# Identity matmuls into an idle PSUM bank, in the waits of TensorE in the first routing and in the last tail

## The chip, the cores and the metric

The kernel runs on one core of a Trainium2 chip. The metric is the device time of one execution in microseconds (us). The engines are TensorE (PE in the profile; its weight loads are PEld), VectorE (DVE), ScalarE (ACT), GpSimd (POOL) and SyncE (SP, which issues the DMAs).

## The reference

Four layers, each added to its input, on an activation of 32 sequences x 64 tokens x 128 features, with a context of the same shape:

```python
x = x + _L0_xattn_ref(_layernorm(x), ctx, ctx)    # r = 0.9 r + ctx*ctx along the tokens; out = q * r
x = x + _L0_ffn_ref(_layernorm(x), ...)           # soft mixture of 8 experts, 64 slots each
x = x + _L1_xattn_ref(_layernorm(x), ctx, ctx, ...)   # 16 heads of 8, learned temperature
x = x + _L1_ffn_ref(_layernorm(x), ...)           # layernorm, dequantised 128->512->128, silu
```

The soft mixture is where most of the work lies:

```python
logits   = einsum('bnd,esd->bnes', rmsnorm(x), rmsnorm(slot_embeds))
dispatch = softmax(logits, over the tokens n)
combine  = softmax(logits, over the 512 slots)
slots    = einsum('bnd,bnes->besd', rmsnorm(x), dispatch)
h        = gelu(slots @ w1 + b1)                  # 128 -> 512, per expert
eo       = h @ w2 + b2                            # 512 -> 128
out      = einsum('bmd,bnm->bnd', eo, combine)
```

The attention computes plain scores, takes from them per head a mean, a mean of the maxima and a variance of the softmax, puts these three through a perceptron 3 -> 64 -> 64 -> 1 to get a temperature, and applies the softmax at that temperature to V.

## The kernel before

The 2048 tokens are cut into 8 groups of 256 (4 sequences, two tiles of 128 tokens). A group passes through five stages. `route` loads it, does the first layer, and computes both softmaxes and the slots (`slotsT_hi` and `slotsT_lo`, a split of each value into two parts for three reduced precision matmuls in `product`, L542 to L544). `experts` is the long one: 16 "first" pieces (128 -> 512, L542 to L544, into the banks `hid`) and 16 "second" pieces (L609, into the bank `pair`), then the combination L579. `turn` transposes the combine weights. `attend` is the attention layer, `feed` the last layer.

The stages of different groups run side by side. Iteration `it` runs the experts of group `it`, `attend` of group `it - 1`, `feed` of group `it - 2` and `route` of group `it + 1`. Each engine has its own instruction stream, written out in one fixed order: `iteration()` walks through the 33 places of an iteration, and the table `STEPS_AT` says at which places a stage takes its next step (a step is what stands between two `yield`s). There is no planner; the order on each engine is the order of this table, and engines meet only through semaphores.

Iterations -1 and 8, 9 have no experts. In iteration -1 (the first routing) TensorE has only `route(0)` and the constants: `first_consts` transposes a block of vectors (after the DMA `vecs_in`, place 4), and the slot embeddings (place 10); `route(0)` does the decay product L620 and the context transposes (place 8), the transposes of `xn` (place 15), the logits in both orientations (place 17, six matmuls of 512 columns and twelve of 256), the transposes of the dispatch weights `DT` L651 (place 27) and the slot products L662 (places 28 and 30). VectorE and ScalarE work between these steps. VectorE also splits the first two pairs of expert weights there (`w_lo`, L1009, places 20 and 26). After that iteration 0 starts with first pieces of the experts.

The last tail is iterations 8 and 9. In iteration 8 TensorE has `attend(7)`: V and K (L685, L690), Q L699, scores L716, the perceptron of the temperature (L727, L733, L738, mean_ready and stats_ready are its inputs), the transposes of P L751, the values L757, the output product L788; and between them `feed(6)` at its places 3, 13, 16 and 27: the transposes of `h3` (L537), the product with fc1 L804, and at place 27 the product with fc2 L816, which comes after the first values. Iteration 9 is `feed(7)` alone: h3, L804, silu on ScalarE (L956), L816, the result and its DMA. In both feeds of the tail the fc1 product writes the banks `hid` and the fc2 product the bank `pair`, as the experts are done. `transposes` and `pe.transpose` are matmuls against the identity `ident`, which GpSimd writes in the first three microseconds; `dve_consts` reaches 1 at 3.9 us.

TensorE's instructions that take fp32 operands appear in the profile as two matmul records each; transposes and the reduced precision products appear as one.

Of the kernel before, what the change touches and what calls it, by code (L numbers as in the profile page):

```python
# [48 lines left out]
GROUPS = B // GB  # L49
# [48 lines left out]
def nth(g, per, n):  # L98

    return g * per + n  # L100


def before(g):

    return not isinstance(g, int) or g > 0
# [34 lines left out]
def build(nc, a, out):  # L140
    with ExitStack() as ctx:
        def sb(name, *shape, dtype=fp32):
            return ctx.enter_context(nc.sbuf_tensor(name, [128, *shape], dtype))
# [26 lines left out]
        ident = sb("ident", 128)  # L170
# [107 lines left out]
        def bank(name, n=1):  # L278
            return ctx.enter_context(nc.psum_tensor(name, [128, 512 * n], fp32))

        hid = [bank("hid0"), bank("hid1")]
        pair = bank("pair")
# [5 lines left out]
        def last(g):  # L288
            return isinstance(g, int) and g == GROUPS - 1

        def ended(g):

            return isinstance(g, int) and g >= GROUPS - 2
# [12 lines left out]
        def feed_banks(g):  # L306

            return (hid[0][:, :], hid[1][:, :], pair[:, 0:TOK]) if ended(g) else (at[0], at[1], mix[:, TOK:2 * TOK])
# [12 lines left out]
        s = {n: ctx.enter_context(nc.semaphore(n)) for n in names}  # L321
# [207 lines left out]
        def _(pe):  # L529
# [5 lines left out]
            def transposes(psum, src, done, n=T):  # L535
                for j in range(n):
                    ins = pe.transpose(psum[:, 128 * j:128 * j + 128], src[:, j, :], ident[:, :])  # L537
                ins.then_inc(s[done], 1)

            def product(out, lhsT, rhs):  # L540

                pe.matmul(out, lhsT[0], rhs[0], start=True, stop=False)  # L542
                pe.matmul(out, lhsT[0], rhs[1], start=False, stop=False)  # L543
                return pe.matmul(out, lhsT[1], rhs[0], start=False, stop=True)  # L544

            pe.wait_ge(s["dve_consts"], 1)

            def first_consts():
                yield
                pe.wait_ge(s["vecs_in"], 16 * VECS)  # L550
                pe.transpose(mix[:, 0:NVEC], vec_rows[0:NVEC, :], ident[0:NVEC, 0:NVEC]).then_inc(s["vecs_up"], 1)
                yield
                pe.wait_ge(s["dve_consts"], 2)
                transposes(at[1], slot_rows, "slotT_up", 4)
                pe.wait_ge(s["dve_consts"], 3)
                yield

# [56 lines left out]
            def route(g):  # L614
                yield
                pe.wait_ge(s["kv_ready"], nth(g, 1, 1))
                if before(g):
                    pe.wait_ge(s["CT_dve"], nth(g, 1, 0))
                    pe.wait_ge(s["CT_act"], nth(g, 1, 0))
                pe.matmul(ra[0][:, 0:TOK], decayT[:, :], kv[:, :, :], start=True, stop=True).then_inc(s["r_up"], 1)  # L620
                pe.wait_ge(s["ctx_in_ready"], nth(g, 16, 16))
                transposes(ra[1], ctx_in, "ctxT_up")
                yield
                yield
                pe.wait_ge(s["xn_ready"], nth(g, 1, 1))
                transposes(ra[0], xn, "xnT_up")
                yield
                pe.wait_ge(s["xnT_hi_ready"], nth(g, 1, 1))
                pe.wait_ge(s["xnT_lo_ready"], nth(g, 1, 1))
                pe.wait_ge(s["ctxT_ready"], nth(g, 1, 1))  # L630
                for j in range(T):
                    t = slice(128 * j, 128 * j + 128)
                    product(ra[j], (xnT_hi[:, t], xnT_lo[:, t]), (snT_hi[:, :], snT_lo[:, :])).then_inc(s["L_up"], 1)
                yield
                if not isinstance(g, int) or g >= 2:
                    pe.wait_ge(s["Dm1_ready"], nth(g - 2, 1, 1))
                for c in range(EP):
                    slots = slice(128 * c, 128 * c + 128)
                    ins = product(at[c // 2][:, TOK * (c % 2):TOK * (c % 2) + TOK], (snT_hi[:, slots], snT_lo[:, slots]),
                                  (xnT_hi[:, :], xnT_lo[:, :]))  # L640
                    if c % 2:
                        ins.then_inc(s["LT_up"], 1)
                yield
                yield
                yield
                yield
                pe.wait_ge(s["DT_ready"], nth(g, 1, 1))
                for j in range(T):
                    pe.wait_ge(s["C_ready"], nth(g, T, j + 1))
                    for c in range(EP):  # L650
                        ins = pe.transpose(ra[j][:, 128 * c:128 * c + 128], DT[:, c, 128 * j:128 * j + 128], ident[:, :])  # L651
                    ins.then_inc(s["D_up"], 1)
                yield
                for j in range(T):
                    if j == 0:
                        pe.wait_ge(s["D_dve"], nth(g, 1, 1))
                        pe.wait_ge(s["D_act"], nth(g, 1, 1))
                    elif before(g):
                        pe.wait_ge(s["h_ready"], nth(g, FIRSTS, 0))
                    for par in range(2):  # L660
                        p = slice(64 * par, 64 * par + 64)
                        pe.matmul(slot_banks[j][par], xn[p, j, :], Dw[p, j, :], start=True, stop=True).then_inc(s["slots_up"], 1)  # L662
                    yield
# [12 lines left out]
            def attend(g):  # L676
# [24 lines left out]
                for j in range(T):  # L701
# [10 lines left out]
                    for half in range(2):  # L712
                        r = slice(64 * half, 64 * half + 64)
                        for par in range(2):
                            b = 2 * j + par
                            ins = pe.matmul(tile_banks(g, j)[64 * par:64 * par + 64, 512 * half:512 * half + 512], QT[r, 64 * b:64 * b + 64], KM[r, b, :, :],  # L716
                                            start=True, stop=True)
# [2 lines left out]
                yield  # L720
                yield

                pe.wait_ge(s["mean_ready"], nth(g, 1, 1))
                pe.wait_ge(s["stats_ready"], nth(g, 1, 1))
                for par in range(2):
                    for f, rows in enumerate((mean_rows[:, par, :, :], mx[:, :, :], var[:, :, :])):
                        ins = pe.matmul(mix[0:MH, TH * par:TH * par + TH], m1_row[:, :] if f == 0 else m1_half[:, par, f, :],  # L727
                                        rows, start=(f == 0), stop=(f == 2))
# [8 lines left out]
                for par in range(2):  # L737
                    ins = pe.matmul(mix[64 * par:64 * par + 64, 192:192 + TH], m3_wide[:, :], h2[:, TH * par:TH * par + TH],  # L738
                                    start=True, stop=True)
# [14 lines left out]
                def values(j):  # L754
# [3 lines left out]
                                            PT[:, j, c, 64 * par:64 * par + 64], V[:, 2 * j + par, c, :], start=True, stop=True)  # L758
                    ins.then_inc(s["av_up"], 1)

                pe.wait_ge(s["Dm1_ready"], nth(g, 1, 1))
                if not isinstance(g, int) or g + 2 < GROUPS:
                    pe.wait_ge(s["LD_ready"], nth(g + 2, T, T))
# [28 lines left out]
            def feed(g):  # L792
                yield
                b0, b1, bz = feed_banks(g)
                pe.wait_ge(s["h3_ready"], nth(g, 1, 1))
                if ended(g):
                    pe.wait_ge(s["h_ready"], nth(GROUPS, FIRSTS, 0))
                else:
                    pe.wait_ge(s["V_ready"], nth(g + 1, T, T))
                transposes(b0, h3, "h3T_up")  # L800
                yield
                pe.wait_ge(s["h3T_ready"], nth(g, 1, 1))
                for c in range(HC):
                    ins = pe.matmul((b0, b1)[c // 2][:, TOK * (c % 2):TOK * (c % 2) + TOK], fc1[:, 128 * c:128 * c + 128], h3T[:, :],  # L804
                                    start=True, stop=True)
                    if c % 2:
                        ins.then_inc(s["u_up"], 1)
                yield
                pe.wait_ge(s["u_ready"], nth(g, T, T))
                if ended(g):  # L810
                    pe.wait_ge(s["eo_ready"], nth(GROUPS, EP, 0))
                else:
                    pe.wait_ge(s["QT_ready"], nth(g + 1, 1, 1))
                for j in range(T):
                    for c in range(HC):
                        ins = pe.matmul(bz[:, 128 * j:128 * j + 128], uT[:, c, 128 * j:128 * j + 128], fc2[:, c, :],  # L816
                                        start=(c == 0), stop=(c == HC - 1))
                ins.then_inc(s["z_up"], 1)
                yield

            all_iterations(pe, experts, {"attend": attend, "feed": feed, "turn": turn, "route": route,
                                 "first_consts": first_consts, "later_consts": later_consts,
                                 "split_first": none, "split_later": none}, steps_first=True)

# [503 lines left out]
```

## Time and profile before

| | |
|---|---|
| time before, median of 3 runs | 540.68 us (539.81 to 541.37) |
| the profiled execution's own time | 538.32 us |
| its span, first to last instruction | 536.4 us |
| mean granted TensorE clock | 0.946 |
| PE busy | 449.3 us (84%), 4810 instructions |
| PEld busy | 371.7 us (69%) |
| DVE busy | 375.6 us (70%) |
| ACT busy | 301.6 us (56%) |
| POOL busy | 84.7 us (16%) |

Busy is the time in which an engine has an instruction of its kind running. The span is shorter than the time of the execution by 1.9 us. The granted clock is the share of full speed (2.4 GHz) at which the chip let TensorE run: 1.00 is 2.4 GHz and 0.50 is 1.2 GHz. The first change of the clock that the trace records is at 22.5 us; for all earlier moments the clock column prints 1.00 without a record behind it.

### The profile page before, as it was taken

Reading aid. Unit: us, or ns where it says so; the run is one execution under the profiler, and the core shown is the slowest. Engines: PE = TensorE matmul, PEld = TensorE weight load, DVE = VectorE, ACT = ScalarE, POOL = GpSimd, SP = SyncE. Lnnn points to the kernel's source line nnn. Section 1 sums busy time; section 2 is a strip of 40 time slices with the busy share of each in tenths; the row PEclk is TensorE's granted clock in tenths of the full one; section 3 lists DMA queues with packets and bytes.
Section 4 is the critical chain, followed back from the end, with each engine's and each line's share of the span. In section 5 each row is a group of like instructions: output and inputs, shape, how many; then the busy total and the mean of one; then the engine's idle time right before and its main releaser. Section 6 shows DMA issues by size and latency. Waiting matters only on the chain.

```text
span 536.4 us, 12184 instructions
## 1 busy us (share of the span) xinstructions
PE 449.3 (84%) x4810; PEld 371.7 (69%) x4810; DVE 375.6 (70%) x900; ACT 301.6 (56%) x565; POOL 84.7 (16%) x115
## 2 busy tenths in 40 slices
PE   2469779989998899889998999989998999695464
PEld 1348667777787778677877778777877788582353
DVE  6655637887859775977878786977697766449642
ACT  1336173577367835874567636782678366631831
POOL 4011002300250006000610034001500060003001
PEclk9958899999999999999999999999999999897576
DMA  4920000000000000000000000000000000000000
GB/s 135 310 70 21 1 2 1 21 1 2 1 27 6 1 1 0 29 0 0 0 29 0 0 0 29 0 0 0 12 1 3 1 1 12 1 1 1 0 11 10
DMA packets 15297, 9.98 MB, mean 19 GB/s; under 512 B 1014, under 2 KB 13856, under 8 KB 15264
## 3 DMA queue, kind: packets, MB, share of 16 engines
q1 hardware_dynamic: 15264, 9.51, 6.0%
q8 instruction: 24, 0.39, 0.3%
q14 instruction: 9, 0.07, 0.0%
HBM read 8.46 MB, written 1.05 MB: 18 GB/s over the span
## 4 chain that ended last, share of the span: by engine, by line
issue 50%; PE 25%; DVE 12%; POOL 6%; ACT 5%; SPq 1%; DMA 0%; POOLq 0%; ACTq 0%; DVEq 0%
PE pair L609 6%; PE hid L542 2%; ACT hT L856 2%; PE hid L544 2%; PE hid L543 2%; PE at L751 1%; POOL f_pow L513 1%; POOL x2b L495 1%; POOL r_pow L471 1%; DVE s L1217 1%; DVE s L1215 1%; PE ra L662 1%; DVE h L1067 1%; PE mix L757 1%; PE at L716 1%
## 5 line engine op out<-in xcount | busy, mean ns | idle before, releaser
L856 ACT ACTIVATE hT<-hid,vecs 128x256 f32<-128x256 f32 x256 | 104.8, 474 | 111.1 <-PE hid L544 111.0
L609 PEld LDWEIGHTS pair<-w,hT 128*64 128x64 f32 x2048 | 111.2, 137 | 24.6 <-issue 20.9
L609 PE MATMUL pair<-w,hT 128*64 128x128 f32 x2048 | 127.8, 277 | 0.2
L542 PE MATMUL hid<-slotsT_hi,w_hi 128*128 128x256 f32 x256 | 81.4, 318 | 5.0 <-DVE slotsT_lo L1161 2.7
L543 PE MATMUL hid<-slotsT_lo,w_hi 128*128 128x256 f32 x256 | 73.4, 287 | 0.0
L544 PE MATMUL hid<-slotsT_hi,w_lo 128*128 128x256 f32 x256 | 73.3, 286 | 0.0
L542 PEld LDWEIGHTS hid<-slotsT_hi,w_hi 128*128 128x128 f32 x256 | 49.7, 194 | 16.7 <-issue 11.5
L508 POOL TENSOR_TENSOR f_pow<-f_pow_in,power 128x2 f32<-128x2 f32 x8 | 5.6, 700 | 300.3 <-DVE f_pow_in L1269 300.3
L543 PEld LDWEIGHTS hid<-slotsT_lo,w_hi 128*128 128x128 f32 x256 | 50.1, 196 | 0.2
L544 PEld LDWEIGHTS hid<-slotsT_hi,w_lo 128*128 128x128 f32 x256 | 49.9, 195 | 0.0
L856 ACT ACT_TABLE_LOAD x22 | 28.2, 1283 | 0.4
L1087 DVE TENSOR_TENSOR eo<-pair,b_all 128x512 f32<-128x512 f32 x32 | 22.0, 688 | 8.0 <-PE pair L609 7.8
L502 POOL TENSOR_TENSOR KM<-KT,head 128x2048 f32<-128x2048 f32 x7 | 25.4, 3625 | 1.5 <-ACT KT L909 1.5
L751 PE MATMUL at<-ident,P 128*128 128x128 f32 x120 | 17.1, 288 | 8.8 <-ACT P L939 8.8
L1235 DVE TENSOR_TENSOR Dm<-Dm,inv_t 128x1024 f32<-128x1024 f32 x16 | 18.9, 1222 | 4.8 <-ACT inv_t L934 4.8
L751 PEld LDWEIGHTS at<-ident,P 128*128 128x128 f32 x120 | 13.5, 146 | 11.7 <-issue 6.7
L1210 DVE TENSOR_REDUCE mx<-at 128x16 f32<-128x1024 f32 x15 | 18.3, 1219 | 3.0 <-PE at L716 3.0
L1217 DVE TENSOR_REDUCE s<-exps 128x16 f32<-128x1024 f32 x16 | 19.3, 1208 | 0.0
L1215 DVE TENSOR_REDUCE s<-exps 128x16 f32<-128x1024 f32 x16 | 19.3, 1208 | 0.0
L939 ACT ACTIVATE P<-Dm 128x1024 f32<-128x1024 f32 x16 | 17.0, 1060 | 3.2 <-DVE Dm L1235 2.6
L1211 DVE TENSOR_TENSOR Dm<-at,mx 128x1024 f32<-128x1024 f32 x15 | 18.4, 1224 | 0.5
L716 PE MATMUL at<-KM,QT 64*64 64x512 f32 x120 | 17.2, 645 | 1.4 <-ACT QT L915 0.6
(237 smaller groups left out, 897.0 us busy)
## 6 DMA issues: line engine op xcount, KB each, us to landing
exps<-in_L_ffn_w SPq DMA_DIRECT2D x4, 512.0 KB, 7.5
w<-in_L_ffn_w SPq DMA_DIRECT2D x4, 512.0 KB, 7.7
x_in<-in_x SPq DMA_DIRECT2D x8, 128.0 KB, 2.2
ctx_in<-in_ctx SPq DMA_DIRECT2D x8, 128.0 KB, 2.2
out<-res SPq DMA_DIRECT2D x8, 128.0 KB, 1.9
P<-in_L_ffn_fc_q SPq DMA_DIRECT2D x2, 256.0 KB, 4.5
P<-in_L_ffn_fc_scales SPq DMA_DIRECT2D x2, 256.0 KB, 5.0
PT<-in_L_ffn_slot_embeds SPq DMA_DIRECT2D x1, 256.0 KB, 3.0
```

What stands on the lines that cost most here:

```text
L502: pool.tensor_tensor(KM[:, :, :, :], KT[:, :].rearrange("p (b n) -> p b n", b=GB).unsqueeze(2).to_broadcast([128, GB, HP, S]), head8[:, :] ...
L542: pe.matmul(out, lhsT[0], rhs[0], start=True, stop=False)
L543: pe.matmul(out, lhsT[0], rhs[1], start=False, stop=False)
L544: return pe.matmul(out, lhsT[1], rhs[0], start=False, stop=True)
L609: ins = pe.matmul(pair[64 * k:64 * k + 64, 128 * b:128 * b + 128], hT[:, p % 2, k, c, 64 * b:64 * b + 64], w2[:, 2 * p + k, c, :], start=( ...
L716: ins = pe.matmul(tile_banks(g, j)[64 * par:64 * par + 64, 512 * half:512 * half + 512], QT[r, 64 * b:64 * b + 64], KM[r, b, :, :], start= ...
L751: ins = pe.transpose(tile_banks(g, j)[:, 128 * c:128 * c + 128], P[:, j, 2 * c:2 * c + 2, :], ident[:, :])
L856: ins = act.activation(hT[:, e // 2 % 2, e % 2, c, :], hid[half][:, TOK * (c % 2):TOK * (c % 2) + TOK], ACT.Gelu, bias=vecs[:, C_B1 + HC * ...
L1087: dve.tensor_tensor(eo[:, p, :, :], pair[:, :].rearrange("p (b d) -> p b d", b=GB), b2_all[:, p, :].unsqueeze(1).to_broadcast([128, GB, D] ...
L1215: dve.tensor_reduce(s1[:, j, :], e1[:, j, :, :], AX, ALU.add)
L1217: ins = dve.tensor_reduce(s2[:, j, :], e2[:, j, :, :], AX, ALU.add)
L1235: dve.tensor_tensor(Dm[:, j, :, :], Dm[:, j, :, :], inv_t[:, j, :].unsqueeze(2).to_broadcast([128, H, S]), ALU.mult).then_inc(s["Dt_ready" ...
```

## The change

Three things are new: a helper `keep_clock(n)` that issues n matmuls of the identity (weights, 128x128) with the identity four times over (moving, 128x512) into all 512 columns of the bank `pair`, each with `start=True, stop=True` and no semaphore; six calls of it, and for the last feed a wait for `res_ready` ahead of the call. Nothing reads what these matmuls write: the next product into `pair` starts with `start=True`.

```diff
+            def keep_clock(n):
+                for _ in range(n):
+                    pe.matmul(pair[:, :], ident[:, :], ident[:, :].unsqueeze(1).to_broadcast([128, 4, 128]), start=True, stop=True)
 first_consts, place 4:
                 yield
+                keep_clock(2)
                 pe.wait_ge(s["vecs_in"], 16 * VECS)
 first_consts, place 10:
                 transposes(at[1], slot_rows, "slotT_up", 4)
+                keep_clock(5)
                 pe.wait_ge(s["dve_consts"], 3)
 route, place 27:
+                if not before(g):
+                    keep_clock(6)
                 pe.wait_ge(s["DT_ready"], nth(g, 1, 1))
 attend, ahead of L727:
+                if last(g):
+                    keep_clock(3)
                 pe.wait_ge(s["mean_ready"], nth(g, 1, 1))
 attend, ahead of the first transposes of P:
+                if last(g):
+                    keep_clock(3)
                 pe.wait_ge(s["Dm1_ready"], nth(g, 1, 1))
 feed, ahead of the transposes of h3:
+                if last(g):
+                    pe.wait_ge(s["res_ready"], nth(g, 1, 1))
+                    keep_clock(5)
                 pe.wait_ge(s["h3_ready"], nth(g, 1, 1))
 feed, behind the transposes of h3:
+                if isinstance(g, int) and g == GROUPS - 2:
+                    keep_clock(5)
                 pe.wait_ge(s["h3T_ready"], nth(g, 1, 1))
```

`before(g)` is false for group 0 alone and `last(g)` is true for group 7 alone, so each call is executed once: 2 + 5 + 6 matmuls in iteration -1, 5 + 3 + 3 in iteration 8 and 5 in iteration 9, 29 in all.

## Rows read from the trace of the kernel before

**Rows 1.** The page: the TensorE clock in 40 slices of 13.4 us.
```profile
PEclk9958899999999999999999999999999999897576
```

**Rows 2.** Chain of waits, opening: start us, us, engine, tile, line.
```profile
14.39 0.61 DVE xn L1067 x2
23.72 1.22 DVE w_lo L1009
```

**Rows 3.** Timeline of PE, opening: start us, us, line, out<-in, [idle before, releaser].
```profile
8.32 0.30 PE L551 MATMUL mix<-ident,vec_rows 45*128 45x45 f32 x1 [8.32 <-DMA vec_rows<-in_L_xattn_w]
10.00 1.06 PE L537 MATMUL at<-ident,PT 128*128 128x128 f32 x4
16.84 0.77 PE L542 MATMUL ra<-snT_hi,xnT_hi 128*128 128x512 f32 x1 [1.04 <-ACT xnT_hi L871]
21.89 0.41 PE L544 MATMUL at<-xnT_hi,snT_lo 128*128 128x256 f32 x1
27.72 1.97 PE L651 MATMUL ra<-ident,DT 128*128 128x128 f32 x8 [5.42 <-DVE DT L1143]
30.47 2.08 PE L662 MATMUL ra<-Dw,xn 64*128 64x512 f32 x4 [0.78 <-ACT Dw L888]
37.00 0.55 PE L542 MATMUL hid<-slotsT_hi,w_hi 128*128 128x256 f32 x1 [2.75 <-DVE slotsT_lo L1161]
```

**Rows 4.** Timeline of DVE, opening, the two reductions of the logits.
```profile
18.50 0.69 DVE L1123 TENSOR_REDUCE nmC<-ra 128x1 f32<-128x512 f32 x1 [1.76 <-PE ra L544]
19.78 0.69 DVE L1123 TENSOR_REDUCE nmC<-ra 128x1 f32<-128x512 f32 x1 [0.59 <-PE ra L544]
```

**Rows 5.** Stretches: length, busy PE, PEld, DVE, ACT, POOL, granted clock, DMA share, GB/s.
```profile
25.50:26.00 0.50, 0.00 (x0) 0.00 (x0) 0.50 (x2) 0.00 (x0) 0.00 (x0) 0.87 1.03 245
37.00:42.90 5.90, 5.90 (x27) 5.90 (x28) 0.72 (x7) 2.90 (x8) 1.54 (x4) 0.50 0.00 0
42.90:47.00 4.10, 4.10 (x61) 3.84 (x59) 1.21 (x3) 2.09 (x6) 0.00 (x0) 1.00 0.02 4
...
510.50:514.00 3.50, 3.41 (x16) 3.27 (x16) 0.69 (x1) 1.66 (x2) 0.00 (x0) 0.50 0.00 0
514.00:518.30 4.30, 4.24 (x82) 3.89 (x80) 1.85 (x6) 0.60 (x1) 0.00 (x0) 1.00 0.02 4
520.80:525.50 4.70, 0.00 (x0) 0.00 (x0) 3.23 (x17) 0.49 (x1) 1.43 (x2) 0.50 0.00 0
...
531.00:533.70 2.70, 2.05 (x16) 1.86 (x16) 0.01 (x1) 0.55 (x2) 0.00 (x0) 0.99 0.00 0
```

**Rows 6.** Chain of waits, last tail, columns as in rows 2.
```profile
503.82 1.47 PE mix L727 x12
506.58 1.28 ACT L934
510.59 1.94 PE at L751 x8
512.53 1.64 PE ra L751 x8
526.89 3.80 PE hid L804 x8
```

**Rows 7.** Timeline of PE and ACT in the tail, columns as in rows 3.
```profile
498.17 3.78 PE L804 MATMUL hid<-h3T,fc 128*128 128x256 f32 x8 [4.65 <-DVE h3T L1289]
501.86 1.57 ACT L956 ACTIVATE uT<-hid,vecs 128x256 f32<-128x256 f32 x4
```

**Rows 8.** Timeline of PE in the steady loop: the same instructions at full clock.
```profile
116.18 0.28 PE L727 MATMUL mix<-var,m_half 128*64 128x32 f32 x2
149.52 1.89 PE L804 MATMUL at<-h3T,fc 128*128 128x256 f32 x8
417.07 1.03 PE L651 MATMUL ra<-ident,DT 128*128 128x128 f32 x8
420.32 1.13 PE L662 MATMUL ra<-Dw,xn 64*128 64x512 f32 x4 [0.47 <-ACT Dw L888]
```

## The prediction

> **What bounds the kernel now.** I read the page's clock slices first, then the stretches with their granted clock, then the chain of waits at both ends, then the timelines of PE for durations at either clock. The slices [rows 1] show full clock (9 is 90% or more) through the whole middle and losses in two places only: the opening (slices 1 to 4, up to 54 us) and the tail (from 482 us). The opening is worse than the slices show. Up to 22.5 us the column has no record behind it, and the durations tell the clock: the four transposes at 10.00 take 1.06 us and the logit matmuls of 16.84 and 21.89 are 0.77 and 0.41 long [rows 3]; eight transposes at known half clock take 1.97 us, at full clock 1.03 [rows 3, 8]. So TensorE ran at 1.2 GHz from its first instruction to about 22 us, at 2.4 while it was idle, was back at 1.2 GHz by 25.9 (3.6 us after its last logit matmul), and stayed there until 42.9 [rows 3, 5]. In the tail it is at 1.2 GHz for most of 487 to 514, and from 520.8 to 531.
>
> At both ends the chain runs through engine after engine, each waiting for the one before; TensorE is not the busiest, but its pieces lie on the chain. A longer or shorter matmul there moves the end. In the middle nothing changes.
>
> **How fast the clock answers.** From 37.0 TensorE worked without a gap and the clock rose at 42.9, after 5.9 us; from 510.6 it worked without a gap and the clock rose at 514.0, after 3.4 us [rows 3, 5, 6]. I take these two as the bounds of when it rises behind the start of gapless work, 4.6 in the middle. It fell 3.6 us after the work ended at 22.3, and at 520.8 after short work with gaps of half a microsecond to one [rows 3, 5].
>
> **Price of one filler.** The trace has no 128x512 fp32 matmul. L804 is four fp32 matmuls of 256 columns: 3.78 us at half clock, 1.89 at full [rows 7, 8], the first including about 0.37 of latency. A filler has twice the columns: at most 1.89 and 0.95 us, at least (3.78 - 0.37) / 2 = 1.71 and 0.85. In a stream I take 1.71 and 0.85. The weights are the same identity each time and load beside the matmuls.
>
> **Opening, part by part.**
>
> *Two fillers, place 4.* They start when `dve_consts` is 1, at 3.9, and end at 3.9 + 3.4 + 0.2 = 7.5. The next instruction waits for the DMA of the vectors until 8.3 [rows 3]. Cost 0; at the upper price 7.7, still 0. If they had no cover they would cost 3.6.
>
> *Five fillers, place 10.* TensorE works without a gap from 8.3 to 11.1 and goes on with the fillers. With a rise 3.4 to 5.9 after 8.3 the clock comes at 11.7 to 14.2, so the five take 4.27 us plus half of the part at half clock: they end between 11.1 + 4.27 + 0.3 = 15.7 and 16.9, plus 0.2. What stands behind them is the transposes of `xn`, which was ready at 15.0 [rows 2] and started at 15.14. Slip 0.7 to 1.9 us, I take 1.2. If the clock did not rise at all: 8.5 us, slip 4.6.
>
> *Logits at full clock.* Behind the transposes (0.66 to 0.44: -0.2), the first three logit matmuls (0.43 apart, 0.21 at full clock, the first less latency: -0.8) bring the first reduction from 18.50 to 17.45 without the slip. After that VectorE waited twice for TensorE, 0.59 us each (the reduction at 19.78 is the first, the one at 21.06 the same) [rows 4]; at full clock the matmuls are 0.64 us per three and the reduction 0.69, so both waits go: -1.2. Sum -2.2. Then VectorE is busy without a wait through w_lo, the sums and the product with 1/sum to 27.67 [rows 2], so this shift arrives there whole. The opposite bound, if a later pair of expert weights or ScalarE takes the place of TensorE, is 0.
>
> *Six fillers, place 27.* With the slip the logits end at 16.84 - 0.24 + 1.2 + 2.7 = 20.5; the fillers take 5.1 and end at 25.8 with latency. `DT` is ready at 27.67 - 2.2 + 1.2 = 26.6. Cost 0 with 0.8 to spare; at half clock they would take 10.2, 4 us over.
>
> *Transposes of DT and slot products at full clock.* L651 1.97 to 1.03, L662 (first bank) 2.08 to 1.13 [rows 3, 8]. Of the first 0.94 only 0.8 counts, as VectorE's copy of the first half comes behind the second w_lo and then sets the start; together -1.7. The clock could fall in the waits between them; then -0.8.
>
> *First pieces of the experts.* VectorE needs 4.3 us for the slots (32.55 to 36.85) and has TensorE idle for 3 us or more before 37.0 [rows 3]; nothing fills that wait, and 3.6 us of idling was enough before. I count these pieces at half clock as before: 0. If the clock held, the 5.9 us of rows 5 would shrink by about 2.3.
>
> Opening: -2.2 - 1.7 + 1.2 = **-2.7 us** at the first expert matmul. Behind it TensorE and VectorE alternate on the chain with no DMA in it, so the shift is kept.
>
> **Tail, part by part.**
>
> *Five fillers behind the transposes of h3.* From 493.5; at full clock (it rose there in this execution) until 497.8. `h3T` is ready at 498.1 [rows 7]. L804 then ends at 500.1 in place of 502.0; its reader on ScalarE starts at 501.86 because of ScalarE's own work [rows 7]. Gain 0, cover 1.8 us: with a late rise (5.9 after the scores began at 489.2) the fillers end at 498.7, still hidden. All at half clock: 502.1, and with L804 505.9, 4 us over.
>
> *Three fillers ahead of the perceptron.* 500.1 + 2.6 = 502.7, before 503.8. L727: 1.47 us becomes 116.18 + 0.28 - 115.57 = 0.9 [rows 6, 8]; ScalarE's table load in front of its reader ends at 504.7, just in time. -0.6, and -0.1 for the small second layer; the third lies beside the table load of 506.58 [rows 6]. Sum -0.7.
>
> *Three fillers ahead of the transposes of P.* They end at 509.0; P is ready at 509.8 after the shift. Then L751: 1.94 + 1.64 [rows 6] becomes 1.03 + 1.03; -1.5. The values and L816 were at full clock already. -2.2 by 518.3.
>
> *Five fillers ahead of h3's last transposes.* `res_ready` is the result of feed 6, done 1 us earlier, so the added wait costs 0; queued behind it are only the fillers and feed 7. TensorE goes idle at 520.8 - 2.2 = 518.6 and is wanted at 525.5 - 2.2 = 523.3 [rows 5]. At full clock the fillers end at 523.0: 0.3 before. The short pieces from 516 to 518.6 have gaps, and the clock had fallen at that place; if it falls and rises after 3.4 us more, +1.4. I take +0.2.
>
> *The last feed at full clock.* Transposes of h3 0.69 to 0.44; L804 3.80 to 1.89 [rows 6, 8]: -2.15. L816 at 531 was at full clock in this execution [rows 5].
>
> Tail: -0.7 - 1.5 + 0.2 - 2.15 = **-4.1 us**.
>
> **Sum.** 538.3 - 2.7 - 4.1 = 531.5 for the profiled execution. Its own time is 2.4 us under the median of the runs shown (540.68). The clock explains why: its rises at 514.0 and 531.0 came as early as they could use them. With the first one 1.5 us later (the middle of the two bounds) the pieces behind cost 0.7 more, and with none before L816 at the end, that product takes 3.8 instead of 2.05, 1.75 more: 2.4 together. The fillers take both away. What the changed kernel has of such luck is the slip behind the fillers, about 0.5 in the middle. Predicted median: **532.0 us**, 1.6% faster than 540.7.
>
> **A rule against it.** Transposes alone filled TensorE from 510.6 to 514.0, and the clock rose at 514.0 [rows 5, 6]. The Trainium skill (TensorE: Matmul & The Clock Gate, "Part 4: PE-mode transpose") says that transpose mode does not count as PE being busy. By that rule the six transposes of 9.6 to 11.1 earn nothing. The row contradicts it here.
>
> **Rivals.**
> 1. *The rise comes later, because the work before the fillers doesn't count* (the mechanism of that rule): counted from 11.1 the clock comes at 14.5 to 17.0, the five fillers end at 17.2 to 18.5, slip 2.0 to 3.3, mean 2.7 in place of 1.2; the last fillers end up to 1.4 later. 531.5 + 0.5 + 1.5 + 0.7 = 534. For it: rises took 5.9 us once. Against: rows 5 at 514.0. Chance 8%.
> 2. *The opening gives nothing*: the expert weights or ScalarE become the late ones before w_lo, or the slip eats it. 532.0 + 2.7 = 534.7. For: DMAs run until 31 us. Against: w_lo waits for nothing on the chain. Chance 12%.
> 3. *The clock falls in the uncovered waits* between the fillers and the work (27 to 30 us, or 516 to 519): +0.9 and +1.4 or more, half of the tail's last gain lost when the rise comes after L804 has begun: 535 to 537. Chance 12%.
> 4. *Slower.* The fillers don't raise the clock, and run at 1.71 us each. The place is each call: +4.6 and +4.9 in the opening, +4 and then +5.1 - 1.8 = +3.3 before the perceptron, +1.6 before P, +3.7 at the end: 22 us, 560. It decides from the point where a call of five takes more than its wait: 4.1, 4.7 and 4.7 us, so a rise more than about 5 us late in each call costs what it brings. Against: full rate work has raised the clock in every gapless stretch. For: an operand that is nearly all zeros was never streamed for so long. Chance 5%; mixtures that end over 540.7 another 2%.
> 5. *Nothing moves*, the fillers don't reach the hardware as work of that kind or both gains are taken up by slips: 540. Chance 3%.
>
> Forecast itself (530 to 534): 58%.
>
> **Numbers.** A measurement of this kernel tells about 0.3% (1.6 us) from no change. Faster by more: 58 + 8 + 12 + 12 = 90%, less 2 for the worst of rival 3: 88%. Slower by more: 7%. Within: 5%. Range: the forecast's own 530 to 534, the unfilled bound below (first pieces partly at full clock, -2) and rivals 1 to 3 above: 529.8 to 536.5.
>
> **What would show it.** Clock column at 1.00 before 16 us with durations of 0.21 us between logit matmuls; `xn` transposes starting at 16 to 17; no idle on PE between the six fillers and DT beyond 1 us; first slot product near 28.5 and first expert matmul near 34.3; the clock low again in the first pieces. In the tail, L804 1.9 us long both times, the perceptron's ScalarE step at 504.7 against 505.3 of before, L751 1.03 each, and the last L804 starting within 1.3 us after h3 is ready. It would be wrong if fillers are 1.7 us each through a whole call, or if a wait ahead of a real instruction is ended by a filler by more than 2 us.

## The result, and the profile after

| | before | after |
|---|---|---|
| time, median | 541.02 us (539.81 to 541.43, 4 runs) | 533.34 us (531.14 to 534.09, 4 runs) |
| ratio | 1 | 0.986, 95% interval 0.983 to 0.989 |
| the profiled execution: own time, span | 538.32, 536.4 us | 534.09, 532.1 us |
| mean granted clock | 0.946 | 0.971 |
| PE busy | 449.3 us | 469.2 us |

The change makes the kernel 1.4% faster; the forecast was 532.0 us, 1.6%. The two profiled executions are 4.2 us apart, the medians 7.7: the profile of before was the quickest execution of its kernel seen by then, the profile of after the slowest of its four. Most of what follows is about this difference.

The call `keep_clock` stands at seven places (the text ahead of the prediction says six; its diff and its sum of 29 matmuls have all seven). Line numbers after the change are up to 18 higher: the second pieces of the experts are L616 (L609 before), the perceptron's matmuls L738, L744, L749 (L727, L733, L738), the transposes of P L762 (L751), the fc1 product L822 (L804), the fc2 product L834 (L816). The fillers are L549.

The page's clock in 40 slices, after (13.3 us each); before is in [rows 1]:

```profile
PEclk9979899999999999999999999999999999698989
```

The opening has gone from 9958 to 9979, the last five slices from 97576 to 98989, but slice 35 (452 to 466 us) is a 6 where before had an 8. The prediction had taken slice 35 for full clock, and slice 5 as well, which is an 8 before and after. In before's trace slice 5 (54 to 67 us) holds this stretch (columns as in [rows 5]):

```profile
60.00:63.40 3.40, 3.40 (x25) 2.88 (x22) 0.82 (x2) 0.00 (x0) 0.00 (x0) 0.50 0.00 0
```

PE's timeline, opening, after (start us, us, line, out<-in, xcount, idle before and what ended it):

```profile
3.97 3.78 PE L549 MATMUL pair<-ident 128*128 128x512 f32 x4 [3.97 <-DVE decayT L998]
8.33 0.33 PE L557 MATMUL mix<-ident,vec_rows 45*128 45x45 f32 x1 [0.58 <-DMA vec_rows<-in_L_xattn_w]
...
10.88 4.97 PE L549 MATMUL pair<-ident 128*128 128x512 f32 x10
15.69 0.38 PE L537 MATMUL ra<-ident,xn 128*128 128x128 f32 x2
...
20.02 5.31 PE L549 MATMUL pair<-ident 128*128 128x512 f32 x12
26.16 1.09 PE L660 MATMUL ra<-ident,DT 128*128 128x128 f32 x8 [0.84 <-DVE DT L1161]
28.03 1.13 PE L671 MATMUL ra<-Dw,xn 64*128 64x512 f32 x4 [0.78 <-ACT Dw L906]
...
33.61 0.55 PE L542 MATMUL hid<-slotsT_hi,w_hi 128*128 128x256 f32 x1 [3.59 <-DVE slotsT_lo L1179]
```

Against [rows 3]: the first filler call is over 0.6 us before the vectors come; the second delays the `xn` transposes from 15.14 to 15.69; the third ends 0.84 us before DT; DT and the slot products run at full clock; the first expert matmul comes at 33.61 in place of 37.00, after 3.59 idle us.

PE's timeline, iteration 7 (its first row) and tail, after:

```profile
455.54 0.30 PE L738 MATMUL mix<-mean_rows,m_row 128*64 128x32 f32 x2 [3.00 <-DVE var L1242]
...
490.44 4.46 PE L549 MATMUL pair<-ident 128*128 128x512 f32 x10
496.33 1.99 PE L822 MATMUL hid<-h3T,fc 128*128 128x256 f32 x8 [1.44 <-DVE h3T L1307]
498.16 2.74 PE L549 MATMUL pair<-ident 128*128 128x512 f32 x6
...
503.36 0.38 PE L744 MATMUL mix<-h,m2T 64*64 64x64 f32 x2 [0.52 <-ACT h L945]
504.58 5.49 PE L549 MATMUL pair<-ident 128*128 128x512 f32 x6
509.87 1.24 PE L762 MATMUL at<-ident,P 128*128 128x128 f32 x8
...
518.39 4.46 PE L549 MATMUL pair<-ident 128*128 128x512 f32 x10
523.36 0.44 PE L537 MATMUL hid<-ident,h 128*128 128x128 f32 x2 [0.52 <-DVE h L1085]
524.44 1.99 PE L822 MATMUL hid<-h3T,fc 128*128 128x256 f32 x8 [0.64 <-DVE h3T L1307]
527.36 2.05 PE L834 MATMUL pair<-fc,uT 128*128 128x128 f32 x16 [0.93 <-ACT uT L974]
```

Each filler appears as two records: five take 4.46 us and three 2.74 at full clock, but the three of 504.58 take 5.49. They ran at half clock, and TensorE went from them to the transposes of P without idling. The first half of P had been ready for 1.8 us by then. Stretches of after (length, busy PE, PEld, DVE, ACT, POOL, granted clock, DMA share, GB/s) show it:

```profile
456.00:466.00 10.00, 9.19 (x73) 8.68 (x74) 2.79 (x4) 5.69 (x10) 0.00 (x0) 0.51 0.01 2
...
503.50:510.20 6.70, 6.21 (x14) 2.78 (x14) 2.79 (x4) 3.93 (x5) 0.00 (x0) 0.50 0.00 0
510.30:532.00 21.70, 15.67 (x137) 11.29 (x136) 7.47 (x28) 4.54 (x8) 2.87 (x4) 1.00 0.04 13
```

and of before, the same microseconds, also in iteration 7:

```profile
456.00:466.00 10.00, 6.09 (x59) 5.64 (x60) 4.13 (x10) 6.36 (x13) 0.00 (x0) 0.83 0.01 2
```

Where the 4.2 us of the two profiles come from, by the start of the same work in each:

| work | before | after | shift |
|---|---|---|---|
| first expert matmul | 37.00 | 33.61 | -3.39 |
| last first pieces of iteration 7 | 454.40 | 450.86 | -3.54 |
| combination of group 7 | 480.91 | 479.07 | -1.84 |
| perceptron, second layer | 505.77 | 503.36 | -2.41 |
| transposes of P | 510.59 | 509.87 | -0.72 |
| values | 514.10 | 511.90 | -2.20 |
| last transposes of h3 | 525.56 | 523.36 | -2.20 |
| last fc2 product | 531.60 | 527.36 | -4.24 |

So 1.7 us of the opening's gain were lost in iteration 7, where no instruction was changed: VectorE's variances hold TensorE idle for 3.0 us and the clock falls. By the trace's clock record it was back after 3.4 us in before's profile (459.4 to 462.8) and after 10.2 us in this one (455.7 to 465.9). And the three fillers ahead of P took 1.7 us, of which the transposes, now at full clock, returned 1.5.

### The profile page after: what moved, and what is told of

It reads as the page before. It is cut to its first block, busy times and chain, and to the rows that moved or that the text cites. A ratio compares the mean times of both kernels' runs of the same rounds, so it can differ in the third digit from the quotient of the medians.

```text
span 532.1 us, 12299 instructions
## 1 busy us (share of the span) xinstructions
PE 469.2 (88%) x4868; PEld 378.5 (71%) x4868; DVE 375.4 (71%) x900; ACT 301.6 (57%) x565; POOL 84.6 (16%) x115
## 4 chain that ended last, share of the span: by engine, by line
issue 49%; PE 27%; DVE 10%; ACT 6%; POOL 5%; SPq 1%; DMA 0%; POOLq 0%; ACTq 0%; DVEq 0%
PE pair L616 7%; PE hid L542 2%; PE pair L549 2%; ACT hT L874 2%; PE hid L544 2%; PE hid L543 2%; PE at L725 1%; POOL f_pow L513 1%; PE at L762 1%; POOL r_pow L471 1%; POOL x2b L495 1%; PE mix L768 1%; PE pair L834 1%; DVE slotsT_lo L1179 1%; PE mix L834 1%
## 5 line engine op out<-in xcount | busy, mean ns | idle before, releaser
L616 PEld LDWEIGHTS pair<-w,hT 128*64 128x64 f32 x2048 | 113.6, 139 | 24.5 <-issue 20.9
L616 PE MATMUL pair<-w,hT 128*64 128x128 f32 x2048 | 130.1, 280 | 0.2
L549 PE MATMUL pair<-ident 128*128 128x512 f32 x58 | 31.2, 688 | 4.0 <-DVE decayT L998 4.0
L549 PEld LDWEIGHTS pair<-ident 128*128 128x128 f32 x58 | 12.2, 220 | 16.5 <-issue 12.5
L762 PE MATMUL at<-ident,P 128*128 128x128 f32 x120 | 16.5, 281 | 4.5 <-ACT P L957 4.5
L1261 DVE TENSOR_SCALAR PT<-at 128x512 f32<-128x512 f32 x15 | 10.3, 687 | 13.1 <-PE at L762 13.1
L762 PEld LDWEIGHTS at<-ident,P 128*128 128x128 f32 x120 | 13.2, 143 | 8.4 <-ACT P L957 3.9
```

The lines of the kernel that those rows point to most:

```text
L549: pe.matmul(pair[:, :], ident[:, :], ident[:, :].unsqueeze(1).to_broadcast([128, 4, 128]), start=True, stop=True)
L616: ins = pe.matmul(pair[64 * k:64 * k + 64, 128 * b:128 * b + 128], hT[:, p % 2, k, c, 64 * b:64 * b + 64], w2[:, 2 * p + k, c, :], start=( ...
L762: ins = pe.transpose(tile_banks(g, j)[:, 128 * c:128 * c + 128], P[:, j, 2 * c:2 * c + 2, :], ident[:, :])
```

## The experiments

Each is compared with the same kernel before, run on the same chip beside it (540 us, 538 to 542). e0 to e3 ran on one chip and the others on a second, so where two variants are compared I use their ratios to before.

### The whole, and its two halves

e0 is the changed kernel again. e1 has only the calls of the first routing, e2 only those of the last tail.

```diff
 e1: -                if last(g): keep_clock(3)            (both, attend)
     -                if last(g): wait res_ready, keep_clock(5)   (feed)
     -                if g == GROUPS - 2: keep_clock(5)    (feed)
 e2: -                keep_clock(2); keep_clock(5)         (first_consts)
     -                if not before(g): keep_clock(6)      (route)
```

> The changed kernel once more, beside the two kernels that hold one half of it each. Theory C (the fillers hold TensorE's clock at 2.4 GHz, gains 3.4 us in the opening and 2 to 5 us in the tail by how the clock falls): 533 to 534 against 541 of before, -7 to -8 us. In its profile the first expert matmul near 33.6 us, and in the tail L762 (transposes of P) at full clock only if the clock did not fall in the perceptron. Rival N (most of the measured gain lies elsewhere, a change of the steady loop's state): the first expert matmul would not move and the gain would show between 60 and 450 us.

> Only the fillers of the first routing (2 + 5 + 6), none in the tail. Theory C: the first expert matmul at 33.6 us as in the changed kernel, the tail as before: -3.0 to -3.5 us, 537.5 to 538. Rival (the opening's shift is lost before the end, as 1.7 us of it was between 455 and 466 us in the changed kernel's profile): -1.7 us on average, 539.3. If that loss is only a matter of where the clock falls there, the mean stays at -3 or more.

> Only the fillers of the last tail (5 + 3 + 3 + 5), the opening as before. Theory C: first expert matmul at 37.0 us; the tail gains 2.4 us by the one profile at hand, and 4 to 5 where the clock does not fall in the perceptron or where before was without full clock for the last product: -4.5 us on average, 536.5. Rival (the tail's fillers run over their waits as often as not): -2 us, 539. With e1 the two must add up to the whole within 1 us if the parts don't touch each other.

| | median us (range) | ratio (95%) |
|---|---|---|
| e0, whole | 532.21 (529.64 to 533.44) | 0.985 (0.982 to 0.988) |
| e1, opening | 535.45 (534.32 to 537.87) | 0.993 (0.990 to 0.995) |
| e2, tail | 534.89 (534.73 to 535.49) | 0.991 (0.989 to 0.994) |

The whole came back at 532.2 us. The first expert matmul starts at 32.84 in e0's profile, 33.95 in e1's and 36.45 in e2's, against 37.00 before, so rival N falls. By ratio the opening gives 4.0 us and the tail 4.6, together 8.6 against 8.0 for the whole: they add up within the intervals. The rival that the opening's shift is lost on the way to the end falls; what was lost in iteration 7 of the profile is a matter of that execution. The profile of e9 below shows the same: its program is the changed kernel's up to the last feed, and its clock was back after 3.4 us there. e2, without the fillers of the opening, met 10.2 us. In e1's profile the same stretch rose again after 3.4 us and its tail, without fillers, was as before (the fc1 product 3.78 us both times, the transposes of P 1.94 and 1.91). e0's profile repeated the loss: 0.55 granted clock between 456 and 466.

In e2's profile the clock held through the perceptron and the fillers before P did what was forecast, while the last call met a fall:

```profile
505.94 2.84 PE L549 MATMUL pair<-ident 128*128 128x512 f32 x6
509.60 1.06 PE L758 MATMUL at<-ident,P 128*128 128x128 f32 x8 [0.81 <-ACT P L953]
...
518.15 6.15 PE L549 MATMUL pair<-ident 128*128 128x512 f32 x10
524.14 0.38 PE L537 MATMUL hid<-ident,h 128*128 128x128 f32 x2
```

Three fillers in 2.84 us, then 0.81 idle before P; but the last five in 6.15, and the transposes of h3 follow without idle, about 1 us late. Executions of one program also differ: e0's six runs have mean granted clocks of 0.971 (532.3 to 533.4 us), 0.977 (530.6 and 532.1) and 0.981 (529.6).

The opening differs as well. PE's timeline of e0:

```profile
14.89 0.41 PE L537 MATMUL ra<-ident,xn 128*128 128x128 f32 x2 [0.99 <-DVE xn L1085]
```

The clock rose at 7.57 in the first call, before TensorE had done anything but fillers (the decay product behind them took 0.70 us against 1.22), where the changed kernel's first profile has 11.92. The five fillers then took 4.46 us and ended 0.99 before `xn` was ready. In the profiles of e1, e4, e8 and e9 they took 5.3 to 5.7 us, and the `xn` transposes started at 16.0 to 16.2. In e5's profile the clock rose at 7.2 and fell again from 17.4 to 20.9, in the logits.

### Is it the work, or that something is issued?

e10 keeps all 29 matmuls where they are and cuts each to 128 columns.

```diff
-   pe.matmul(pair[:, :], ident[:, :], ident[:, :].unsqueeze(1).to_broadcast([128, 4, 128]), start=True, stop=True)
+   pe.matmul(pair[:, 0:128], ident[:, :], ident[:, :], start=True, stop=True)
```

> The changed kernel with each of the 29 fillers cut from 512 to 128 columns: as many instructions at the same places, a quarter of the streaming. Theory (it is the amount of work that holds the clock, not that something is issued): the waits stay mostly idle (K5 takes 1.3 us of 4 to 5), the clock falls in them as before, nearly nothing of the gain is left: 538 to 540 against 540 of before. Rival (any matmul in the wait does): 532 to 533, as the changed kernel.

539.69 us (537.55 to 540.96), ratio 0.999 (0.997 to 1.001): no gain is left that these runs could tell from none. PE's timeline of e10:

```profile
21.34 1.50 PE L549 MATMUL pair<-ident 128*128 128x128 f32 x12
27.49 1.97 PE L660 MATMUL ra<-ident,DT 128*128 128x128 f32 x8 [4.66 <-DVE DT L1161]
...
523.00 2.34 PE L549 MATMUL pair<-ident 128*128 128x128 f32 x10
...
529.09 3.67 PE L822 MATMUL hid<-h3T,fc 128*128 128x256 f32 x8 [0.64 <-DVE h3T L1307]
```

The fillers fill 1.50 of a wait of 6.2 us, and the DT transposes and the fc1 product are as slow as before (1.97 against 1.97, 3.67 against 3.78). What the change brings is full clock for the real work behind the waits; the instructions as such, the new wait and the changed order bring nothing.

e3 makes each filler out of eight transposes of the identity.

```diff
-   pe.matmul(pair[:, :], ident[:, :], ...)
+   for _ in range(8):
+       pe.transpose(pair[:, 0:128], ident[:, :], ident[:, :])
```

> Tail fillers only, as e2, but each filler of 128x512 is replaced by eight 128x128 transposes of the identity into the same bank, which stream as many columns in as much time (0.85 us at full clock, 1.71 at half). Theory C as the trace of before has it (the clock rose at 514.0 after nothing but transposes): same as e2 within 0.5 us, granted clock 1.00 in most of the fillers, the last L822 1.99 us long. Rival, the rule of the Trainium skill (TensorE: Matmul & The Clock Gate, Part 4: PE-mode transpose) that transposes don't count as work: the clock stays at 0.50 through the filler calls, each call of five takes 8.5 us and runs 4 us over its wait, +8 to +15 us against before.

The kernel that ran had the calls of the opening too, all seven; it is to be read against e0, not e2. It took 531.93 us (531.47 to 532.46), ratio 0.986 (0.983 to 0.989), e0's 0.985. A stretch of its tail, and PE's timeline of the last feed:

```profile
491.00:524.00 33.00, 27.33 (x266) 24.28 (x264) 19.66 (x44) 17.40 (x24) 2.89 (x4) 1.00 0.02 5
...
515.78 4.53 PE L550 MATMUL pair<-ident 128*128 128x128 f32 x40
520.76 0.44 PE L537 MATMUL hid<-ident,h 128*128 128x128 f32 x2 [0.45 <-DVE h L1086]
521.84 1.99 PE L823 MATMUL hid<-h3T,fc 128*128 128x256 f32 x8 [0.64 <-DVE h3T L1308]
```

From 491 to 524 the clock is at 1.00 with transposes as fillers, and forty of them take 4.53 us where five fillers take 4.46. In the opening they took 5.74 (matmuls 4.97), but there the clock rose only at 13.12 in place of 11.92; before that moment the clock column has no record. These fp32 transposes hold the clock as matmuls do. The Trainium skill (TensorE: Matmul & The Clock Gate, "Part 4: PE-mode transpose") says that the full clock doesn't engage for this mode, as it doesn't count as PE-busy in the same way; this run differs from it, as the row at 514.0 [rows 5, 6] did, and the measurement decides.

### What a filler costs where it runs over

```diff
                 if last(g):
                     pe.wait_ge(s["res_ready"], nth(g, 1, 1))
-                    keep_clock(5)
+                    keep_clock(10)
```

> The changed kernel with ten fillers in place of five in the last feed: what a filler costs that runs over its wait. Theory: the five took 4.5 us of a wait of 4.98, so ten end 3.8 us late at full clock and everything behind is at full clock as before: +3.8 us against the changed kernel (532.2): 536.0. Rival: a filler in a full queue costs less than its streaming time, +1 to +2.

535.19 us (533.61 to 536.64), ratio 0.992 (0.989 to 0.995), 0.007 or 3.6 us over e0's 0.985 (0.982 to 0.988). The intervals leave the size of that wide; the profile settles it. It has the ten at 515.95, 8.75 us long, and the transposes of h3 directly behind at 524.53. That is 8.58 us after the start of the fillers, where the changed kernel has 4.97: 3.6 us more. A filler costs its streaming time, 0.86 us, from the moment its wait is over. The rival (+1 to +2) falls.

### The three fillers ahead of P

```diff
-                if last(g):
-                    keep_clock(3)
                 pe.wait_ge(s["Dm1_ready"], nth(g, 1, 1))
```

> The changed kernel without the three fillers ahead of the transposes of P (L762). In two profiles of the changed kernel the clock had fallen in the perceptron (503.4, 502.5) and the three fillers ran at 1.2 GHz, 1.8 us over their wait, then the clock rose in the transposes. Theory: what they cost there they give back in the transposes (3.6 us at half clock without them, 2.2 with them) and in the values and L834 behind, so without them the time is the same or up to 1.5 us more: 532.2 to 533.7. Rival: the fillers there are a net loss, since they run over: 530.5 to 531.5.

533.46 us (532.88 to 536.43), ratio 0.990 (0.987 to 0.993) against 0.985: 2.5 us slower than with them, the intervals just overlapping. They are not a net loss, though in the profiles of the changed kernel, e0 and e9 they ran over (in e5's they did not). That they gain more than the 1.5 us of the theory is not shown. In e4's profile P's transposes took 1.94 and 1.92 us at half clock, without a filler before them.

e6 tries to hold the clock through the perceptron instead:

```diff
-                    keep_clock(3)     # ahead of L738
+                    keep_clock(4)
 ...
+                if last(g): keep_clock(1, w=2)    # ahead of the wait for hid1_ready; w*128 columns
+                if last(g): keep_clock(1, w=2)    # ahead of the wait for hid2_ready
```

> The changed kernel with four fillers in place of three ahead of the perceptron and a half filler (256 columns, 0.43 us at full clock) in each of the two waits of 0.5 us inside it. Theory (the clock falls there because those 4 us hold too little work): it stays at 2.4 GHz through the perceptron, the three fillers before P take 2.8 us and end before P is ready, -1.8 us in the executions in which it fell before, -1 us in the mean: 531.2. Rival: the half fillers delay hid2 and t by up to 0.4 us each, or the clock falls all the same: 0 to +0.5.

531.00 us (530.74 to 532.49), ratio 0.984 (0.982 to 0.987), 0.4 us under e0, which the intervals can't tell from 0; the forecast of -1 is not shown. Its profile did what was meant (granted clock 1.00 from 489.9 to 524.0), and the spread of its runs is 1.8 us against e0's 3.8.

### The idle places that the change left

e5 adds four fillers behind the slot products of group 0:

```diff
                         pe.matmul(slot_banks[j][par], ...).then_inc(s["slots_up"], 1)
+                    if j == T - 1 and not before(g):
+                        keep_clock(4)
                     yield
```

> The changed kernel plus four fillers behind the slot products of group 0, where TensorE idles 3.6 us for VectorE before the first expert matmul. Theory: the clock, which fell at 32.4 and rose again at 39.2 in the changed kernel, stays at 2.4 GHz; the first pieces, 27 matmuls at 0.21 us each, halve up to ScalarE's rate (0.84 us per piece): L616 starts 1.5 to 2.3 us earlier relative to the first L542; -1.5 to -2.3 us, 530.2 against 532.2. Rival: ScalarE's gelu is the bound there and takes the gain: -0.5 us.

529.53 us (526.53 to 531.44), ratio 0.979 (0.976 to 0.983), 3 us under e0's 0.985 (0.982 to 0.988); the intervals just overlap. PE's timeline of e5:

```profile
30.18 3.70 PE L549 MATMUL pair<-ident 128*128 128x512 f32 x8
33.84 0.36 PE L542 MATMUL hid<-slotsT_hi,w_hi 128*128 128x256 f32 x1
...
38.94 2.84 PE L616 MATMUL pair<-w,hT 128*64 128x128 f32 x48
```

From the first expert matmul to L616 it is 5.10 us in place of 7.12 (40.73 - 33.61). That is 2.0 us of the 3; e5's profile also has no fall in the perceptron, where the changed kernel's has one. The rival that ScalarE takes the gain falls.

e7 joins e5 and e6 and puts three fillers in two more waits, with another idle bank:

```diff
+   # route(1), ahead of the transposes of xn
+                if isinstance(g, int) and g == 1:
+                    pe.wait_ge(s["x1_ready"], nth(g, 1, 1))
+                    keep_clock(3, ra[0])
+   # attend(6), ahead of mean_ready
+                if isinstance(g, int) and g == GROUPS - 2:
+                    pe.wait_ge(s["CT_dve"], nth(g + 1, 1, 1))
+                    pe.wait_ge(s["CT_act"], nth(g + 1, 1, 1))
+                    keep_clock(3, ra[0])
```

> e5 and e6 together, and three fillers each in two further waits, into the bank ra[0], which nobody uses then: ahead of the transposes of xn of group 1 (3.35 us idle) and ahead of the perceptron of group 6 in iteration 7 (3.0 us idle, where the clock fell at 455.7 and cost 1.7 us in the changed kernel). Theory: -2 (slot wait), -1 (perceptron), -1.5 (group 1), -1.2 to -2 (iteration 7): 526 to 528, granted clock above 0.99. Rival: in the middle VectorE or ScalarE are the bound and the gain of the two new places is lost: 529.

526.35 us (526.29 to 526.87), ratio 0.975 (0.972 to 0.978). The stretches of e7:

```profile
40.00:60.00 20.00, 19.02 (x179) 14.96 (x175) 14.94 (x45) 6.66 (x15) 1.91 (x1) 1.00 0.05 14
450.00:480.00 30.00, 24.66 (x320) 20.16 (x318) 15.81 (x48) 13.51 (x28) 2.10 (x3) 0.99 0.01 2
...
510.40:513.70 3.30, 3.30 (x5) 1.35 (x4) 2.27 (x13) 0.37 (x1) 1.04 (x2) 0.50 0.00 0
```

526 to 528 was forecast, but the run does not separate the four parts. The falls at 56 and 456 us are gone. Two stay: one under the last fillers (510.4 to 513.7), as in e2, and one from 479.6 to 483.0, around the scores of the last attention. That second one stands in every profile here, e8's too (480.4 to 483.8). Ahead of it TensorE waits 1.9 us for the layernorm's result `y`, and no variant filled that wait. e8 puts a filler of 384 columns ahead of the wait for `ao` and one of 128 ahead of the wait for `aoT`:

```diff
+                if last(g):
+                    pe.wait_ge(s["res_ready"], nth(g, 1, 1))
+                    keep_clock(1, w=3)
                 pe.wait_ge(s["ao_ready"], nth(g, T, T))
 ...
+                if last(g):
+                    keep_clock(1, w=1)
                 pe.wait_ge(s["aoT_ready"], nth(g, 1, 1))
```

> e7 plus a filler of 384 columns ahead of the last transposes of ao (0.9 us idle) and one of 128 columns ahead of the last output product (0.5 us idle); the wait for res_ready moves with them. In e2, e5 and e7 the clock fell there (at 518.1, 512.4, 510.3), the five last fillers took 5.6 to 6.2 us in place of 4.5 and the last transposes of h3 came 0.6 to 1 us late. Theory: the clock holds, L537 of h3 starts on time, -0.5 to -1 us against e7 (526.35): 525.5 to 525.9. Rival: the small fillers delay aoT and the output by 0.1 to 0.3 us each on the chain and take back what they give: 526.3.

525.88 us (524.96 to 526.18), ratio 0.974 (0.971 to 0.977); mean granted clock 0.997. PE's timeline of e8:

```profile
510.48 4.46 PE L550 MATMUL pair<-ident 128*128 128x512 f32 x10
515.46 0.44 PE L537 MATMUL hid<-ident,h 128*128 128x128 f32 x2 [0.53 <-DVE h L1104]
```

The last call is back at 4.46 us and ends in time. The step from e7 is 0.5 us, inside the intervals, and two of e8's six runs have a mean granted clock of 0.990, under the 0.993 of all of e7's. e8 is faster than both kernels of this case, 2.6% under before and about 1.1% under the change.

## Why the prediction was right, and where it was not

The forecast was 532.0 us, range 529.8 to 536.5; the two medians of the changed kernel are 533.3 and 532.2. The sum behind it fits the profiled execution less well: 531.5 was forecast for it and 534.1 measured. The opening gave 3.4 us (2.7 forecast), iteration 7 took 1.7 (0), and the tail gave 2.4 (4.1). That the median lies closer is in part luck: before's profile was a quick execution and after's the slowest of its four. Point by point:

- *What bounds the ends, and how.* Right, and shown: with the fillers too short to keep the clock up, the gain is gone (e10), and where they keep it up the work behind the waits takes its full-clock time (1.09 for DT, 1.99 for fc1).
- *Price of one filler.* Right: forecast 0.85 and 1.71; five take 4.46 at full clock, three 5.49 at half, each with about 0.2 to 0.4 of latency.
- *Two fillers, place 4.* Cost 0, as forecast (ended at 7.75, the vectors came at 8.33).
- *Five fillers, place 10.* Slip forecast 1.2 (0.7 to 1.9), measured 0.55 (15.69 against 15.14) in this profile. The call took 4.97 us, so nearly all of it was at full clock; the clock rose at 11.92, 3.6 us after 8.3, at the early end of the two bounds. Other profiles have 0.9 to 1.1 (e1, e4, e8, e9) or none (e0), so the term is right in kind and depends on when the clock rises. That it could rise in the first call already (e0) was not foreseen.
- *Logits, DT, slots.* Forecast -2.2 and -1.7 without the slip. With the slip of 0.55 that makes -3.35; measured -3.39.
- *Six fillers, place 27.* Took 5.31, 0.84 us before DT was ready; forecast 5.1 and 0.8.
- *First pieces of the experts at half clock again.* Right (0.41 us long until 38.9), and e5 gives the price of leaving it: 2.0 us by the profiles, where the prediction had about 2.3.
- *"In the middle nothing changes."* This step failed. The middle is not at full clock throughout: TensorE runs at 1.2 GHz from 60.0 and from 459.4 for 3.4 us each before. I had read the 8s of slices 5 and 35 in [rows 1] as part of a full middle. At 456 us the clock took 10.2 us to come back in both profiles of the changed kernel, and 1.7 us were gone. The change does not cause this, as e9 and e1 (3.4 us) and e2 and e10 (10.2 us) show: it happens with and without the opening's fillers. Both places cost before as well, and e7 filled them.
- *Tail, fillers behind the transposes of h3 and ahead of the perceptron.* Right: hidden, L822 at 1.99, perceptron's shift -0.57 (from -1.84 to -2.41) where -0.7 was forecast.
- *Three fillers ahead of P.* This step failed in the profiled execution: taken at full clock, ready 0.8 before P. The clock had fallen in the perceptron, whose small matmuls with waits of 0.5 to 1.1 us I had not looked at as a place where it could fall; the call took 5.49 us and slipped 1.8. Of the 2.2 us forecast for the stretch from the combination to the values only 0.36 came (-1.84 to -2.20). The prediction named "fillers are 1.7 us each through a whole call" as a sign of being wrong, and by that sign this step was: three in 5.49. The forecast had no term for it. Rival 3 had the mechanism, a fall in a wait between filler and work, but named other places. In e2's profile the clock held and the step was as forecast, and so in e5's.
- *Last feed.* Forecast -2.15 and +0.2; measured -2.04 from the h3 transposes to the end (-2.20 to -4.24), no slip there, about 1 us of slip in e2 (the case that was priced at +1.4).
- *From the profile to the median.* The forecast said that before's profile was 2.4 us luckier than its median, and that the change removes that. The median's gain (7.7, 8.0) is indeed larger than the profiles' (4.2), and the tail alone gives 4.6 where the terms of the profile's sum said 4.1. The clock goes with before's spread: each run's mean granted clock is on record, and among the twelve runs beside e0 those with 0.946 took 538.1 to 538.8 us, with 0.943 539.8 to 540.3, with 0.940 540.5 and 540.8, and with 0.937 541.4. Which pieces met the lower clock is not recorded, so the two terms of the 2.4 us (0.7 and 1.75) are not shown. And the change did not remove the luck: e0 still spreads over 3.8 us. With nearly all waits filled the spread is 0.6 us (e7, 5 runs) and 1.2 us (e8, 6 runs) against 538 to 542 before. The mean clock is not all of it: e9's runs at 0.978 go from 534.0 to 536.6, and e10's quickest run (537.6) has one of its lowest clocks, 0.943.
- *Slower (rival 4) and late rise (rival 1).* Neither. The fillers raise the clock (e0, at 7.57) and hold it, though their operand is mostly zeros; e3 shows that the rule behind rival 1 doesn't hold here.

Open: why the clock comes back after 3.4 us at 456 us in some executions and after 10.2 in others; what the fall at 480 us costs in e7 and e8; and whether e6's edit by itself gains anything.

## What to carry to other kernels

Where TensorE's matmuls lie on a chain of waits, read the granted clock of each stretch, and price the real work behind each wait at half against full clock; if it is worth more than the risk, put matmuls of a constant into a bank that is free at that place. Fill the waits between the first filler and the last real work, the small ones too (with 384 and 128 columns there, e8's profile has no fall at that place, though the 0.5 us it gained are inside the intervals), with less than the wait holds: a filler that runs over costs its own time, twice as much if the clock has already fallen. Take the gain from medians of several runs: here the profile of before was 2.4 us off its median.

## What the runs showed of the hardware

- Transposes of fp32 data keep TensorE's clock up like matmuls: 0.986 against 0.985 of before's time with one or the other as fillers. The clock also rose behind 3.4 us of nothing but transposes (514.0 in before's profile).
- An identity times an identity, nearly all zeros, raises and keeps it as well (e0: 7.57, before any other matmul); as many instructions with a quarter of the columns don't (0.999).
- An fp32 matmul of 128x512 streams in 0.85 us at full clock (five in 4.46 with latency) and about 1.7 at half (three in 5.49 with latency, at a granted clock of 0.50).
- Executions of one program meet different falls of the clock: e0's six runs have mean granted clocks of 0.971 to 0.981, and the quickest, with 0.981, is 3.8 us faster than the slowest, with 0.971. The fall in the perceptron stands in the profiles of after and e0 and not in those of e2 and e5.
- The clock fell in the perceptron (503.4 in after's profile) behind small matmuls, with idle gaps of 1.1 and 0.5 us ahead of and between them.
